# Decoder block: the feed-forward entry with a float32 low-rank product, the third normalisation on ScalarE and the low-part subtractions on GpSimd

## The diff under test

The low-rank entry product is one float32 product for each of four channel groups in place of three fp32r products, and its operands are no longer split. The third normalisation is a ScalarE activation with scale and bias; VectorE forms the bias, a 128x1 `shift`. The subtractions for `bu_s` and `bd_s` go from VectorE to GpSimd, and those for the gate and up weights are done in two instructions in place of four. The cast of `bu_s` goes from slot 64 to slot 63. Buffers and semaphores follow, and are left out here.

```diff
             def lora_in(hf):
-                pe.wait_ge(a_lo, 1)
-                pe.wait_ge(t3_lo, 4 * hf + 4)
+                pe.wait_ge(in_ff[0], 3 * 16)
+                pe.wait_ge(t3_out, 4 * hf + 4)
                 for k in range(KC):
-                    mm = three(pe, ps[0:STK, 3 + hf, :], a_h[:, k, :], a_l[:, k, :],
-                               xc_h[:, k, :], xc_l[:, k, :], k == 0, k == KC - 1)
+                    mm = pe.matmul(ps[0:STK, 3 + hf, :], a_raw[:, k, :], xc[:, k, :], start=(k == 0),
+                                   stop=(k == KC - 1))
                 mm.then_inc(umm, 1)
...
                 act.wait_ge(t3, b + 1)
                 if b >= 4:
                     act.wait_ge(umm, 1)
-                act.copy(xc_h[:, :, (b % 4) * S:(b % 4 + 1) * S],
-                         ps[:, t3_bank[b], :].rearrange("p (k t) -> p k t", k=KC)).then_inc(t3_hi, 1)
+                act.copy(xc[:, :, (b % 4) * S:(b % 4 + 1) * S],
+                         ps[:, t3_bank[b], :].rearrange("p (k t) -> p k t", k=KC)).then_inc(t3_out, 1)
+
+            def norm_c(b):
+                act.wait_ge(shifted, b + 1)
+                if b >= 2:
+                    act.wait_ge(t3, b - 1)
+                elif b == 0:
+                    act.wait_ge(tile_mm, TE * 2 * KV)
+                act.activation(xn3[:, b % 2, :], xres[:, b, :], ACT.Identity, bias=shift[:, b:b + 1],
+                               scale=rstd[:, 2, b:b + 1]).then_inc(xnd, 1)
...
                 if n == TAIL + 2:
                     act.wait_ge(in_ff[0], 3 * 16)
-                    act.copy(a_h[:], a_raw[:]).then_inc(a_hi, 1)
                     act.copy(g1_h[:], g1_raw[:]).then_inc(g_hi, 1)
                 if n == TAIL + 3:
                     act.copy(g3_h[:], g3_raw[:]).then_inc(g_hi, 1)
                 if n == TAIL + 4:
                     act.wait_ge(in_ff[1], 2 * 16)
                     act.copy(bg_s[:], bg_raw[:]).then_inc(bs_hi, 1)
+                if n == TAIL + 5:
+                    act.copy(bu_s[:], bu_raw[:]).then_inc(bs_hi, 1)
                 if n == SLOTS:
-                    act.copy(bu_s[:], bu_raw[:]).then_inc(bs_hi, 1)
                     act.wait_ge(womm, SLOTS - B)
                     act.wait_ge(in_ff[2], 3 * 16)
...
                 if TAIL + 3 <= n <= SLOTS:
                     split_c(n - TAIL - 3)
+                if n >= TAIL + 2:
+                    norm_c(n - TAIL - 2)
                 if 1 <= n <= SLOTS:
                     split_p(n - 1, turn)
                 if n >= TAIL + 3:
...
             split_sum(0)
             split_c(4)
+            norm_c(6)
             load_table(ACT.Silu)
             act.wait_ge(in_ff[3], 16)
             for i in range(2 * UPS):
                 silu(i)
+                if i == 1:
+                    norm_c(7)
                 if not alone(i):
...
-            def stack_lo(stk, raw, src, count, done):
-
-                dve.wait_ge(src, count)
-                dve.tensor_tensor(stk[64:STK, :], raw[64:STK, :], f(stk[64:STK, :]), ALU.subtract)\
-                   .then_inc(done, 1)
-
             def split_sum(hf):
                 cols = slice(hf * HALF, (hf + 1) * HALF)
                 dve.wait_ge(xs_hid, hf + 1)
                 dve.tensor_tensor(xs_l[:, cols], xs_f[:], f(xs_h[:, cols]), ALU.subtract)\
                    .then_inc(xs_lod, 1)
-                if hf == 0:
-                    stack_lo(bu_s, bu_raw, bs_hi, 2, bu_lod)
                 dve.wait_ge(u_hid, hf + 1)
                 dve.scalar_tensor_tensor(out=u_s[32:64, cols], in0=ps[32:64, 3 + hf, :], scalar=LORA_SCALE,
                                          in1=f(u_s[32:64, cols]), op0=ALU.mult, op1=ALU.subtract)\
...
             def split_c(b):
                 cols = slice((b % 4) * S, (b % 4 + 1) * S)
-                dve.wait_ge(t3_hi, b + 1)
-                dve.tensor_tensor(xc_l[:, :, cols], ps[:, t3_bank[b], :].rearrange("p (k t) -> p k t", k=KC),
-                                  f(xc_h[:, :, cols]), ALU.subtract).then_inc(t3_lo, 1)
+                dve.wait_ge(t3_out, b + 1)
                 if b == 4:
                     dve.wait_ge(xs_lod, 1)
-
                 dve.tensor_reduce(xs_f[:, cols], ps[:, t3_bank[b], :].rearrange("p (k t) -> p t k", k=KC),
                                   AX.X, ALU.add).then_inc(xsum, 1)
 
-            def norm_c(b):
+            def shift_c(b):
+
                 dve.wait_ge(powd, B // 2 + B + 1 + b)
-                if b >= 2:
-                    dve.wait_ge(t3, b - 1)
-                elif b == 0:
-                    dve.wait_ge(tile_mm, TE * 2 * KV)
-                apply_norm(xn3[:, b % 2, :], 2, b).then_inc(xnd, 1)
+                dve.scalar_tensor_tensor(out=shift[:, b:b + 1], in0=mv[:, 2, b, 0:1], scalar=-1.0,
+                                         in1=rstd[:, 2, b:b + 1], op0=ALU.mult, op1=ALU.mult).then_inc(shifted, 1)
...
                 if n >= TAIL + 1:
                     dve.wait_ge(o_hid, n - 1)
                     split_o(n - 2)
+                if n >= TAIL + 2:
+                    shift_c(n - TAIL - 2)
                 if n < SLOTS:
...
                     split_p(n - 1, turn)
-                if n >= TAIL + 2:
-                    norm_c(n - TAIL - 2)
                 if n >= TAIL + 1:
...
             for n in tail_slots:
                 slot(n)
-                if n == SLOTS + 1:
-                    stack_lo(bd_s, bd_raw, bd_hi, 1, bd_lo)
+            shift_c(B - 2)
             dve.wait_ge(in_ff[3], 16)
             for i in range(2 * UPS):
+                if i == 1:
+                    shift_c(B - 1)
                 gate_up(i)
...
-                if i < 2:
-                    norm_c(B - 2 + i)
                 if i == 1:
                     split_c(5)
...
+            def stack_lo(stk, raw, src, count, done):
+
+                pool.wait_ge(src, count)
+                pool.tensor_tensor(stk[64:STK, :], raw[64:STK, :], f(stk[64:STK, :]), ALU.subtract)\
+                    .then_inc(done, 1)
+                pool.wait_ge(done, 1)
+
             for n in tail_slots:
                 slot(n)
-                if n == TAIL + 2:
-                    pool.wait_ge(a_hi, 1)
-                    pool.tensor_tensor(a_l[:], a_raw[:], f(a_h[:]), ALU.subtract).then_inc(a_lo, 1)
-                if TAIL + 3 <= n <= SLOTS:
-
-                    i, piece = divmod(n - TAIL - 3, 2)
-                    hi, lo, raw = ((g1_h, g1_l, g1_raw), (g3_h, g3_l, g3_raw))[i]
-                    cols = slice(piece * FF // 2, (piece + 1) * FF // 2)
-                    pool.wait_ge(g_hi, i + 1)
-                    pool.tensor_tensor(lo[:, cols], raw[:, cols], f(hi[:, cols]), ALU.subtract)\
-                        .then_inc(g_lo, 1)
                 if n >= TAIL + 1:
                     inverse_c(n - TAIL - 1)
+                if TAIL + 3 <= n <= TAIL + 4:
+
+                    i = n - TAIL - 3
+                    hi, lo, raw = ((g1_h, g1_l, g1_raw), (g3_h, g3_l, g3_raw))[i]
+                    pool.wait_ge(g_hi, i + 1)
+                    pool.tensor_tensor(lo[:], raw[:], f(hi[:]), ALU.subtract).then_inc(g_lo, 1)
+                if n == TAIL + 5:
+                    pool.wait_ge(powd, B // 2 + B + n - TAIL)
+                    stack_lo(bg_s, bg_raw, bs_hi, 1, bg_lod)
                 if n == SLOTS:
-
-
-                    pool.wait_ge(powd, B // 2 + 2 * B - 2)
-                    pool.wait_ge(bs_hi, 1)
-                    pool.tensor_tensor(bg_s[64:STK, :], bg_raw[64:STK, :], f(bg_s[64:STK, :]), ALU.subtract)\
-                        .then_inc(bg_lod, 1)
-                    pool.wait_ge(bg_lod, 1)
+                    pool.wait_ge(powd, B // 2 + B + n - TAIL)
+                    stack_lo(bu_s, bu_raw, bs_hi, 2, bu_lod)
             inverse_c(B - 1)
...
             r = FQ - (FT - 1) * P
             pool.tensor_tensor(g2_l[0:r, FT - 1, :], g2_raw[0:r, FT - 1, :],
                                f(g2_h[0:r, FT - 1, :]), ALU.subtract).then_inc(g2_lo, 1)
+            pool.wait_ge(g2_lo, 1)
+            stack_lo(bd_s, bd_raw, bd_hi, 1, bd_lo)
```

More of the change, by code:

```diff
@@ L105, in decoder_block @@
         rstd = sb(ctx, "rstd", [P, 3, B])
+        shift = sb(ctx, "shift", [P, B])
         nmx = sb(ctx, "nmx", [P, 2, HG])
@@ L176, in decoder_block @@
         a_raw = sb(r1, "a_raw", [P, KC, STK])
-        a_h = sb(r1, "a_h", [P, KC, STK], F32R)
-        a_l = sb(r1, "a_l", [P, KC, STK], F32R)
         bg_s = sb(r1, "bg_s", [STK, FF], F32R)
@@ L181, in decoder_block @@
         a2c = sb(r1, "a2c", [P, FT * 4, RANK])
-        gap_1 = sb(r1, "gap_1", [P, 52 * 256 - 7 * FF - 3 * KC * STK - TOK - FT * 4 * RANK])
+        gap_1 = sb(r1, "gap_1", [P, 52 * 256 - 7 * FF - KC * STK - TOK - FT * 4 * RANK])
         r2 = ExitStack()
@@ L190, in decoder_block @@
         xn3 = sb(r2, "xn3", [P, 2, D])
-        xc_h = sb(r2, "xc_h", [P, KC, HALF], F32R)
-        xc_l = sb(r2, "xc_l", [P, KC, HALF], F32R)
```

(9 more changed lines are left out.)

## The program it belongs to

```python
def _qlora_linear(x, wq, A, B):
    w = jnp.tile(wq, (1, 4))
    base = x @ w.T
    lora = x @ A.T @ B.T
    return base + lora * LORA_SCALING
gate = jax.nn.silu(_qlora_linear(x, w1q, a1, b1))
up = _qlora_linear(x, w3q, a3, b3)
return _qlora_linear(gate * up, w2q, a2, b2)
...
x = x + _L0_attn_ref(_layernorm(x, axis=-1), L0_attn_w1, L0_attn_w2, L0_attn_b2, L0_attn_sparse_mask)
x = x + _L0_xattn_ref(_layernorm(x, axis=-1), ctx_4096, ctx_4096, mask_BxSxS2_ff0, L0_xattn_wq, L0_xattn_wk, L0_xattn_wv, L0_xattn_wo, 0)
x = x + _L0_ffn_ref(_layernorm(x, axis=-1), L0_ffn_w1q, L0_ffn_a1, L0_ffn_b1, L0_ffn_w3q, L0_ffn_a3, L0_ffn_b3, L0_ffn_w2q, L0_ffn_a2, L0_ffn_b2)
```

## Baseline

| | before |
|---|---|
| median of 3 runs | 731.62 us (728.8 to 731.97) |
| the profiled execution's own time | 731.16 us |
| its span | 729.0 us |
| mean granted TensorE clock | 0.995 |
| busy PE / DVE / ACT / POOL | 703.2 / 502.2 / 301.1 / 350.5 us |
| DVE, busy tenths of the last eight slices | 6 6 7 9 9 8 6 5 |
| PE, the same slices | 9 9 9 8 9 9 9 7 |

### One profiled run, no edit

The page is one execution under the profiler, slowest core; times in us unless marked ns, Lnnn a source line. Parts: engine busy times, 40 slices in busy tenths (PEclk is TensorE's granted clock), DMA queues, the critical chain, the costliest instruction groups (busy, mean ns, idle before and its releaser), DMA issues. The chain is left out here.

```text
span 729.0 us, 11789 instructions
## 1 busy us (share of the span) xinstructions
PE 703.2 (96%) x3624; PEld 582.4 (80%) x3624; DVE 502.2 (69%) x1303; ACT 301.1 (41%) x901; POOL 350.5 (48%) x298
## 2 busy tenths in 40 slices
PE   6799999999999999999999999999999999989997
PEld 5577888888888888888888888888888887766674
DVE  5877766666666566667656656666666667999865
ACT  4553234443534342534343434344434436735431
POOL 1688634353546243536453426465343333656532
PEclk9899999999999999999999999999999999999999
DMA  8522111111111010111110001121000006000011
GB/s 298 177 86 88 31 43 29 31 43 31 45 45 43 30 29 29 43 29 44 48 53 15 29 29 43 29 72 43 30 29 16 1 1 197 1 1 1 0 58 58
DMA packets 19630, 35.50 MB, mean 49 GB/s; under 512 B 2635, under 2 KB 3659, under 8 KB 19587
## 3 DMA queue, kind: packets, MB, share of 16 engines
q1 hardware_dynamic: 19587, 35.01, 15.7%
HBM read 32.91 MB, written 2.10 MB: 48 GB/s over the span
## 5 line engine op out<-in xcount | busy, mean ns | idle before, releaser
L1238 POOL TENSOR_TENSOR pr<-pr,rc 128x512 f32<-128x512 f32 x64 | 66.6, 1041 | 294.7 <-DVE rc L1061 294.7
L733 ACT CAST pT_h<-ps 128x512 fp32r<-128x512 f32 x64 | 37.6, 587 | 242.1 <-PE ps L520 242.1
L1002 DVE TENSOR_TENSOR pT_l<-ps,pT_h 128x512 fp32r<-128x512 f32 x64 | 44.2, 691 | 101.5 <-ACT pT_h L733 101.5
L257 PE MATMUL ps<-wo_h,o_h 128*128 128x512 f32 x256 | 105.9, 413 | 2.7 <-DVE o_l L1025 2.5
L1209 POOL TENSOR_TENSOR qr<-qr,rot 128x512 f32<-128x512 f32 x80 | 102.4, 1288 | 10.0 <-DVE rot L951 9.8
L771 ACT ACTIVATE pr<-pr,nmx 128x128 f32<-128x128 f32 x256 | 99.8, 394 | 13.0 <-DVE nmx L1042 13.0
L257 PE MATMUL ps<-xT_h,wq_h 128*128 128x512 f32 x256 | 104.1, 407 | 0.8 <-DVE rot L951 0.7
L259 PE MATMUL ps<-wo_h,o_l 128*128 128x512 f32 x256 | 100.8, 394 | 0.0
L259 PE MATMUL ps<-xT_h,wq_l 128*128 128x512 f32 x256 | 100.2, 391 | 0.0
L258 PE MATMUL ps<-wo_l,o_h 128*128 128x512 f32 x256 | 100.1, 391 | 0.0
L258 PE MATMUL ps<-xT_l,wq_h 128*128 128x512 f32 x256 | 99.7, 389 | 0.0
(11 more groups left out here) (156 smaller groups left out, 1516.6 us busy)
## 6 DMA issues: line engine op xcount, KB each, us to landing
stg<-in_stream SPq DMA_DIRECT2D x96, 256.0 KB, 2.6
xres<-in_x SPq DMA_DIRECT2D x8, 256.0 KB, 6.9
out<-ost SPq DMA_DIRECT2D x8, 256.0 KB, 2.1
spm<-in_spmask SPq DMA_DIRECT2D x1, 1024.0 KB, 8.1
g_raw<-in_w1q SPq DMA_DIRECT2D x1, 688.0 KB, 4.0
g_raw<-in_w3q SPq DMA_DIRECT2D x1, 688.0 KB, 6.9
bg_raw<-in_bg_rows SPq DMA_DIRECT2D x1, 516.0 KB, 8.5
bu_raw<-in_bu_rows SPq DMA_DIRECT2D x1, 516.0 KB, 10.3
```

Source lines behind the costliest of these rows:

```text
L257: pe.matmul(dst, a_hi, b_hi, start=first, stop=False)
L1002: dve.tensor_tensor(pT_l[:], ps[:, 4, :], f(pT_h[:]), ALU.subtract).then_inc(pT_lod, 1)
L1238: pool.tensor_tensor(pr[:, n % 2], pr[:, n % 2], rc[:, n % 2, :].rearrange("p (h a) -> p h a", a=1) .to_broadcast([P, HG, P]), ALU.mult).t ...
```

## Forecast, written ahead of the run

The prediction took TensorE as the bound where the change acts. It summed 3.1 us of waits saved, less 1.2 for the float32 product and 0.2 for the slots, to 1.7 us faster: 729.9 us, range 726.8 to 732.9.

## Measured

The edit cost 0.87% of the run time.

The changed kernel takes 736.16 us (median of six runs, 735.31 to 738.4); the kernel before, beside it, 729.62 us (728.8 to 731.97). The ratio is 1.0087, with a 95% interval of 1.0065 to 1.0109: it is slower by about 0.9%, 6.3 us. The profiled executions took 735.76 us (span 733.5) and 731.16 us (span 729.0), at a granted clock of 0.995 in both.

The account below looks back on a forecast made before the run.

Parts of the forecast that it names:

- VectorE's backlog at the feed-forward entry: At the feed-forward entry, VectorE's work around 640 to 656 us makes TensorE wait; removing it was to save 3.1 us.
- TensorE's wait for the channel sums: At the feed-forward entry, TensorE's 0.9 us wait for the channel sums was to vanish.
- The first wait: At the feed-forward entry, TensorE's wait for the first gated tile was to shrink from 2.2 to about 1.3 us.
- The float32 product: On TensorE, four float32 products take 3.4 us against 2.8 us a half: 0.6 us lost each, 1.2 us together.
- I allow 0.2 us: Last attention slots: ScalarE gains a pass of about 0.6 us a slot ahead of the exponentials; 0.2 us loss allowed.
- ScalarE's extra pass: Rival in six slots: with the bu_s cast, delays exponentials and probability copies, 0.6 us a slot, about 733.5 us; slower given 0.12.
- a later first Silu: Feed-forward entry: ScalarE normalises the seventh batch before loading the Silu table, so the first gated tile's wait stays about 1.3 us.
- The sign: Around 640 to 656 us, a VectorE normalisation stretched to 2.41 us beside GpSimd, counted among work the change removes.

## Looking back

### Why the prediction was wrong

The prediction was 729.9 us, 1.7 us faster than the time before that it was given. The kernel became slower by 0.87%.

- **That VectorE's backlog at the feed-forward entry had a price, about 3.1 us, was right.** With the subtractions and the normalisation gone from VectorE, the changed kernel runs from its first gate and up tile to the end in 81.34 us in place of 84.25. Most of it, 2.7 us, lies in the first four gate and up tiles (10.30 us in place of 13.02). The stretch holds even 0.6 us of the slower product, so the gain is 3.5 us. TensorE's wait for the channel sums went from 0.9 us to nothing. The first wait, for the first gated tile, fell only from 2.2 to 1.8 us, not to 1.3.
- **The float32 product was sized right.** The four float32 products of a half take 3.43 us where twelve short ones took 2.83: 0.6 us lost a half, as estimated.
- **The step that failed is "I allow 0.2 us" for the last attention slots, where ScalarE gains the normalisation.** The stretch from slot 61 of the 64 attention slots to the first gate and up tile grew by 9.0 us, of which 0.6 are the slower product. The step counted what ScalarE takes on and left out what VectorE gets: a 128x1 product that makes the bias, in front of the score masks. It needs the power that GpSimd has just formed, and GpSimd's next instruction is now the whole low part of an entry weight, 3.15 us of reading SBUF; before, half of it (1.66 us) ran ahead of the power. So the two meet nearly by construction, with GpSimd 0.10 us ahead, and the small product with its two SBUF operands waits for the long one to end: 3.06 and 3.08 us in place of 0.15, ahead of the score masks of its slot.
- **This is the main cause of the loss.** With the mean of the first five sequences written to PSUM, the product took 0.15 us beside the same subtraction, and the time went from a ratio of 1.0087 to 1.0018: 0.69% of the 0.87%, about 5 us. With GpSimd made to wait for the product, the ratio was 1.0022. And the product with GpSimd's new order, put into the kernel before, made it 0.48% slower by themselves. In the changed kernel the two holds come to 5.8 us; TensorE's clock, granted at 0.56 behind a wait of 2.43 us in slot 64, cost 1.4 us more.
- **The rival that was named, ScalarE's extra pass, is real but is the smaller part.** It was put at 0.6 us a slot and 733.5 us. The pass takes 0.81 us, and with the held products out of the way the three slots from 61 to 64 took 18.5 us together in place of 17.1, 1.4 us. Its second effect, a later first Silu, was foreseen but sized too small. With the mean in PSUM, the seventh normalisation and then a table load of 1.28 us stand ahead of the first Silu, TensorE waits 2.57 us where 1.3 had been forecast, and its granted clock is 0.63 in the next 3.3 us. With the table loaded ahead of that normalisation, that kernel went from 730.46 to 727.61 us. In the changed kernel itself this wait was 1.8 us, and the granted clock was 1.00 behind it. With the mean in PSUM a third product, that of the sixth sequence, is held for 1.51 us in the chain that leads to the first Silu; in the changed kernel it took 0.15 us. How much of the 2.57 us this hold makes stays open. With the normalisation back on VectorE and all else as changed, the kernel took 727.79 us, 0.13% less than the kernel before.
- **The sign was in the profile and was read the wrong way.** A normalisation on VectorE had taken 2.41 us in place of 0.54 beside a GpSimd subtraction. Another in the last slots had taken 1.70 us, and the subtraction for the low part of the channel sums 2.10 us in place of 0.69. The prediction took the first as a cost that the change removes; it was also a sign of what a new VectorE instruction with its operands in SBUF can pay beside GpSimd's longer ones.

Not tried: the bias product on another engine, the normalisation elsewhere in ScalarE's order, and all the bias products free of GpSimd at once. How the 1.4 us of the slots divides between the pass itself and its wait for the bias stays open.

### What to carry to other kernels

When GpSimd's work is moved or regrouped, or VectorE gets a new instruction, list what VectorE runs beside GpSimd with all its operands in SBUF: such an instruction, however small, can be held until GpSimd's ends (here 3.06 us for one of 0.15). An instruction that GpSimd releases just ahead of its own long one collided with it here in two slots of three; letting the short one go first, or taking one operand from PSUM, brought it back to 0.15 us. And a wait of a TensorE that is otherwise full has to be read together with the granted clock behind it: here 1.4 us were lost behind a wait of 2.4.

### What was not expected of the hardware

- An instruction with one element in each partition was held longer than one with 512: the product took 2.91 us more than alone (3.06 against 0.15), the 128x512 normalisation on VectorE 1.14 us more (1.68 against 0.54). What counted was how much of GpSimd's instruction was left: the product ended 0.01 us behind it, the normalisation 0.28 us.
- Writing the mean and the variance to PSUM was nearly free: the aggregation took 0.19 us in place of 0.18.
- Cutting TensorE's wait for the first gated tile from 2.57 to 1.07 us, with the table loaded earlier, saved 2.7 us, more than the difference: behind the longer one the granted clock was 0.63 for 3.3 us, behind the shorter 1.00.
